# Two adjacency products on one core: half of the natural tiles multiplied with split operands, half in full precision

## The edit

The natural tiles m = 0, 1 of each block still meet e in full precision as weights. The tiles m = 2, 3 become the 512-wide moving operand: ScalarE makes their high part (`n_high`), GpSimd the low part (`n_low`), and the weights are e split into high and low columns (`e_hl`). Their sum arrives as rows in `t_ps`, is copied (`t_copy`) and added to t by four small products per strip (`rows_of_t`). VectorE takes over one of four copies of turned tiles. The last strip's t is kept unsplit (`tF`), and its products take the turned blocks whole, in full precision. To fit, `acc` goes from two banks to one, `HA` from 3 to 2 and `SLOTS` from 13 to 12. The constants on GpSimd are made after e. In stage B the chunks X and Y of a row alternate, and `T0l` moves to GpSimd.

```diff
-SLOTS = 13
+SLOTS = 12
-HA = 3
+HA = 2
+FULL = NU_A - 2 * NB
...
-        chunks += [("X", r, j, j == xs[0], j == xs[-1]) for j in xs]
-        chunks += [("Y", r, j, j == ys[0], j == ys[-1]) for j in ys]
+        row = [((2 * n + 1) / len(xs), ("X", r, j, n == 0, j == xs[-1])) for n, j in enumerate(xs)]
+        row += [((2 * n + 2) / len(ys), ("Y", r, j, n == 0, j == ys[-1])) for n, j in enumerate(ys)]
+        chunks += [chunk for _, chunk in sorted(row, key=lambda c: c[0])]
...
-        acc = phase_a.enter_context(nc.psum_tensor("acc", [P, 2, RB], F32))
+        acc = phase_a.enter_context(nc.psum_tensor("acc", [P, RB], F32))
+        t_ps = phase_a.enter_context(nc.psum_tensor("t_ps", [P, RB], F32))
...
+        def by_act(u):
+            return u % 4 != 1
...
GpSimd:
+            def n_low(s):
+                pool.wait_ge(n_hi_ready, s + 1)
+                if s >= 2:
+                    pool.wait_ge(nat_used, 2 * s - 2)
+                g.tensor_tensor(n_lo[:, s % 2, :, :], nat[:, s % NAT, 2:4, :], f32(n_hi[:, s % 2, :, :]),
+                                ALU.subtract).then_inc(n_lo_ready, 1)
...
ScalarE:
+            def n_high(s):
+                act.wait_ge(nat_in[s % NAT], 16 * (s // NAT + 1))
+                if s >= 2:
+                    act.wait_ge(nat_used, 2 * s - 2)
+                a.activation(n_hi[:, s % 2, :, :], nat[:, s % NAT, 2:4, :], ACT.Copy).then_inc(n_hi_ready, 1)
+            def t_copy(J):
+                act.wait_ge(nat_used, 20 * J + 20)
...
+                a.activation(tS[:, :], t_ps[:, :], ACT.Copy).then_inc(t_copied, 1)
             def t_high(J):
-                act.wait_ge(nat_used, 20 * J + 20)
+                act.wait_ge(t_row, J + 1)
...
                 if p % 20 == 0 and 0 <= p < NU_A:
+                    t_copy(p // 20)
+                if u % 2 == 0 and 2 * LAG <= u < NU_A - 2:
+                    n_high(u // 2 + 1)
+                if p % 20 == 0 and 0 <= p < NU_A:
                     t_high(p // 20)
                 mid_act(u)
-                if 0 <= p + 1 < NU_A and p >= 0:
+                if 0 < p + 1 < FULL:
                     hi_a(p + 1)
-                if 2 * LAG <= u < NU_A:
+                if 2 * LAG <= u < NU_A and by_act(u):
                     turn_copy(u)
...
VectorE:
-                if 0 <= p + 1 < NU_A and p >= 0 and not by_pool(p + 1):
+                if p >= 0 and p + 1 < FULL:
                     lo_a(p + 1)
+                if u < NU_A and not by_act(u):
+                    turn_copy(u)
                 if p % 2 == 0 and 1 <= p // 2 <= NBLK:
                     add(p // 2 - 1)
...
TensorE, turn_pair_a(u):
-                        last = mm(t_of[J % 2][:, k, :], nat[:, s % NAT, m, k * P:(k + 1) * P], evec[:, i * TB + m, :],
-                                  start=i == 0 and k == 0 and m == 0, stop=i == NB - 1 and k == m == TB - 1)
+                        if m < 2:
+                            mm(t_of[J % 2][:, k, :], nat[:, s % NAT, m, k * P:(k + 1) * P], evec[:, 2 * i + m, :],
+                               start=i == 0 and k == 0 and m == 0, stop=False)
+                    if kk == 0 and i == 0 and h == 0 and J:
+                        rows_of_t(J - 1)
                 turned_tile.then_inc(transposed, 1)
...
+                mm(t_ps[:, :], e_hl[:, 2 * i + h, :], n_hi[:, s % 2, h, :], start=i == h == 0, stop=False)
+                mm(t_ps[:, :], e_hl[:, 2 * i + h, :], n_lo[:, s % 2, h, :], start=False,
+                   stop=i == NB - 1 and h == 1).then_inc(nat_used, 1)
+            def rows_of_t(J):
+                pe.wait_ge(t_copied, J + 1)
+                for k in range(TB):
+                    last = mm(t_of[J % 2][:, k, :], tS[:, k * P:(k + 1) * P], r_sum, start=False, stop=k == TB - 1)
+                last.then_inc(t_row, 1)
             def products_a(p):
...
-                if h == 0 and s >= 2:
-                    pe.wait_ge(added, s - 1)
+                if h == 0 and s >= 1:
+                    pe.wait_ge(added, s)
+                if p >= FULL:
+                    pe.wait_ge(t_hi, NB)
+                    for kk in range(2):
+                        k = 2 * h + kk
+                        last = mm(acc[0:D, :], tF[:, k, :], aT[:, slot_of(s), k, :], start=k == 0, stop=k == 3)
+                    last.then_inc(strip_used, 1)
+                    return
```

More of the change, by code:

```diff
@@ L150, in build @@
         RING0 = 6656
-        VW0 = RING0 + SLOTS * 8192
-        TT0 = VW0 + 10240 + NAT * 8192
+        NLO0 = RING0 + SLOTS * 8192
+        VW0 = NLO0 + 8192
+        EHL0 = VW0
+        EV0 = EHL0 + 10240
+        NHI0 = EV0 + 5120
+        TS0 = NHI0 + 8192
+        NAT0 = TS0 + 2048
+        TT0 = NAT0 + NAT * 8192
         HACC0 = TT0 + 4096
@@ L155, in build @@
         LO0 = HI0 + HA * 4096
-        SP0 = LO0 + HR * 4096
-        assert SP0 + 3328 + arena_base <= SBUF_END
+        assert LO0 + HA * 4096 + arena_base <= SBUF_END
         aT = at("aT", RING0, [P, SLOTS, TB, RB])
@@ L167, in build @@
         vw = at("vw", VW0, [P, NT, 2 * P], F32R)
-        evec = at("evec", VW0, [P, NT, D])
-        nat = at("nat", VW0 + 10240, [P, NAT, TB, RB])
+        e_hl = at("e_hl", EHL0, [P, NT // 2, P], F32R)
+        evec = at("evec", EV0, [P, NT // 2, D])
+        e_tmp = at("e_tmp", RING0 + 5 * 8192, [P, NT // 2, D])
+        n_hi = at("n_hi", NHI0, [P, 2, 2, RB], F32R)
+        n_lo = at("n_lo", NLO0, [P, 2, 2, RB], F32R)
+        nat = at("nat", NAT0, [P, NAT, TB, RB])
+        tS = at("tS", TS0, [P, RB])
         tT = at("tT", TT0, [P, 2, TB, P], F32R)
-        sqa = at("sqa", TT0, [P, TB, D])
-        sqb = at("sqb", TT0 + 1024, [P, TB, D])
+        tF = at("tF", TT0 + 2048, [P, TB, D])
+        sqa = at("sqa", VW0 + 40960, [P, TB, D])
+        sqb = at("sqb", VW0 + 41984, [P, TB, D])
         hacc = at("hacc", HACC0, [P, N])
@@ L185, in build @@
         loA = at("loA", LO0, [P, HA, 2, RB], F32R)
-        hiB = at("hiB", HI0 - 4096, [P, HR, 2, RB], F32R)
-        loB = at("loB", LO0, [P, HR, 2, RB], F32R)
+        hiB = at("hiB", VW0 + 45056, [P, HR, 2, RB], F32R)
+        loB = at("loB", HI0, [P, HR, 2, RB], F32R)
         hT = at("hT", HI0, [D, 2, OCT * P])
@@ L192, in build @@
         tmpw = at("tmpw", LO0 + 6144, [P, OCT, D])
[L193 to L196, removed]
+        w_ui = at("w_ui", TS0, [D, 2, D])
+        dg_row = at("dg_row", TS0 + 512, [NT, P])
+        wk = at("wk", TS0 + 1024, [P, 4, D])
+        T0t = at("T0t", VW0 + 43008, [P, 2, TB, D])
         vw_hi, vw_lo = vw[:, :, 0:P], vw[:, :, P:2 * P]
@@ L205, in build @@
         psT = phase_a.enter_context(nc.psum_tensor("psT", [P, 4, RB], F32))
-        acc = phase_a.enter_context(nc.psum_tensor("acc", [P, 2, RB], F32))
+        acc = phase_a.enter_context(nc.psum_tensor("acc", [P, RB], F32))
+        t_ps = phase_a.enter_context(nc.psum_tensor("t_ps", [P, RB], F32))
         t_acc = phase_a.enter_context(nc.psum_tensor("t_acc", [P, 2, RB], F32))
         phase_a.close()
+        with nc.psum_tensor("low", [P, 4, RB], F32):
+            with nc.psum_tensor("turned_ps", [P, 2, RB], F32) as turned_all:
+                pass
         with nc.psum_tensor("below", [P, 6, RB], F32):
@@ L216, in build @@
         w_ps = t_acc[:, 1, :]
-        turned_ps = acc[0:D, :, :]
+        turned_ps = turned_all[0:D, :, :]
         pd_row = psT[:, 0, 0:NT]
@@ L229, in build @@
         h0_t, h0_tc, h0_w, w_scaled, e_ready = (sem(n) for n in ("h0_t", "h0_tc", "h0_w", "w_scaled", "e_ready"))
+        e_hi, e_split, n_hi_ready, n_lo_ready, t_copied, t_row = (
+            sem(n) for n in ("e_hi", "e_split", "n_hi_ready", "n_lo_ready", "t_copied", "t_row"))
         part_ready, part_out, part_in, part_beta = (
             sem(n) for n in ("part_ready", "part_out", "part_in", "part_beta"))
-        transposed, nat_used, turned, hi_ready, lo_ready, lo_pool, strip_used, added = (
-            sem(n) for n in ("transposed", "nat_used", "turned", "hi_ready", "lo_ready", "lo_pool", "strip_used",
+        transposed, nat_used, turned_act, turned_dve, hi_ready, lo_ready, strip_used, added = (
+            sem(n) for n in ("transposed", "nat_used", "turned_act", "turned_dve", "hi_ready", "lo_ready", "strip_used",
                              "added"))
@@ L252, in f32, with wait_turned, slot_of, block_left @@
             return ap.bitcast(F32)
[L254 to L261, removed]
+        def by_act(u):
+            return u % 4 != 1
+        def wait_turned(eng, u):
+            acts = sum(by_act(v) for v in range(u + 1))
+            eng.wait_ge(turned_act, acts)
+            if u >= acts:
+                eng.wait_ge(turned_dve, u + 1 - acts)
+        def slot_of(s):
+            return (s + 6) % SLOTS
+        def block_left(eng, s):
+            if 2 * s >= FULL:
+                eng.wait_ge(strip_used, 2 * s + 2)
+            else:
+                eng.wait_ge(lo_ready, 2 * s + 2)
+            block_stored(eng, s)
         def block_stored(eng, s):
@@ L291, in load_b @@
```

(142 more changed lines are left out.)

12 lines of the change are left out of this document (3 added, 9 removed).

## The computation

```python
h = relu(layernorm(x))
u = par_u[0]*par_u[1] * (diag_u[:, None] * h[:2048] @ W_u) + h[:2048]
i = par_i[0]*par_i[1] * (diag_i[:, None] * h[2048:] @ W_i) + h[2048:]
e = concatenate([u, i])
x = x + layernorm(adj @ (adj.T @ e)) * gamma + beta + h
h = relu(layernorm(x))
# Chebyshev recurrence, K = 4
T0, T1 = h, adj @ h
T2 = 2 * adj @ T1 - T0
T3 = 2 * adj @ T2 - T1
x = x + T0 @ w0 + T1 @ w1 + T2 @ w2 + T3 @ w3 + bias
```

## The kernel as it stood

| what | value |
|---|---|
| time, median of 3 | 1373.23 us (1372.77 to 1374.96) |
| profiled execution, its own time | 1375.25 us |
| its span in the profile | 1373.1 us |
| granted clock of TensorE, mean | 0.975 |
| TensorE busy, whole span | 1285.1 us (94%) |
| TensorE busy in 160 to 610 us (stage A) | 450.0 of 450 us |
| VectorE and ScalarE busy in 160 to 610 us | 213.3 and 272.9 us |
| one block in that stretch (two starts of `hiA`, 404.49 and 407.76 us, are a half-step apart) | 6.54 us |
| TensorE waiting for `loA` of GpSimd, 640 to 735 us | 17.6 us |
| VectorE, one `loB` of stages B to D | 1255 ns |

### One profiled run, no edit

How to read it: one execution, slowest core, us unless ns; L and a number is a source line. 1 busy time by engine, 2 the same in 40 slices (tenths; PEclk the granted TensorE clock), 3 DMA queues, 4 the chain that set the end, 5 groups by cost and what they waited for, 6 DMA issues and landing times.

```text
span 1373.1 us, 20999 instructions
## 1 busy us (share of the span) xinstructions
PE 1285.1 (94%) x8313; PEld 1090.4 (79%) x8313; DVE 883.1 (64%) x918; ACT 882.1 (64%) x976; POOL 112.9 (8%) x125
## 2 busy tenths in 40 slices
PE   5999999999999999999956889899999999999998
PEld 4999999999999999999844566677777777876666
DVE  4114444444444454444458998888877878889997
ACT  2356565656565656565635777777776677778886
POOL 2000000000000000000065221111111200000000
PEclk9899999999999999999977899999999999999999
DMA  5599999999999999999644799999898888999994
GB/s 171 189 416 370 321 324 321 318 327 320 322 322 323 323 323 317 330 320 322 244 188 154 283 389 344 359 355 347 336 339 325 299 329 335 360 369 378 422 420 171
DMA packets 106195, 436.84 MB, mean 318 GB/s; under 512 B 14668, under 2 KB 14708, under 8 KB 66164
## 3 DMA queue, kind: packets, MB, share of 16 engines
q1 hardware_dynamic: 105360, 434.45, 87.3%
q0 software_dynamic: 384, 1.05, 0.2%
q10 hardware_dynamic: 356, 0.02, 0.0%
HBM read 328.01 MB, written 107.48 MB: 317 GB/s over the span
## 4 chain that ended last, share of the span: by engine, by line
PE 76%; DVE 9%; issue 6%; ACT 4%; POOL 2%; DMA 1%; SPq 1%; DVEq 0%; POOLq 0%; ACTq 0%
PE t_acc L788 19%; PE psT L786 13%; PE acc L803 7%; PE accs L882 7%; PE acc L804 6%; DVE loB L713 6%; PE accs L885 6%; PE accs L887 5%; PE accs L886 5%; PE accs L883 5%; ACT hiB L530 3%; DMA nat<-in_adj 1%; PE fin L907 1%; POOL loA L381 1%; PE t_acc L837 1%
## 5 line engine op out<-in xcount | busy, mean ns | idle before, releaser
L713 DVE TENSOR_TENSOR loB<-blkT,hiB 128x1024 fp32r<-128x1024 f32 x420 | 503.8, 1255 | 67.7 <-ACT hiB L530 65.4
L788 PEld LDWEIGHTS t_acc<-evec,nat 128*128 128x128 f32 x3200 | 464.7, 196 | 16.1
L788 PE MATMUL t_acc<-evec,nat 128*128 128x64 f32 x3200 | 470.1, 249 | 0.0
L640 DVE TENSOR_TENSOR loA<-aT,hiA 128x1024 fp32r<-128x1024 f32 x190 | 236.7, 1246 | 348.5 <-ACT hiA L468 348.5
L530 ACT ACTIVATE hiB<-blkT 128x1024 fp32r<-128x1024 f32 x420 | 424.8, 1055 | 50.4 <-PE accs L887 29.5
L786 PE MATMUL psT<-ident,nat 128*128 128x128 f32 x1600 | 448.3, 280 | 1.0 <-DMA nat<-in_adj 0.7
L461 ACT ACTIVATE aT<-psT 128x1024 f32<-128x1024 f32 x200 | 205.0, 1026 | 259.3 <-PE psT L786 259.3
L786 PEld LDWEIGHTS psT<-ident,nat 128*128 128x128 f32 x1600 | 307.8, 192 | 9.9 <-DMA nat<-in_adj 0.9
L882 PE MATMUL accs<-hiB,vw 128*128 128x512 f32 x440 | 196.7, 447 | 25.6 <-DVE loB L713 24.7
L468 ACT ACTIVATE hiA<-aT 128x1024 fp32r<-128x1024 f32 x200 | 209.4, 1048 | 1.9 <-PE acc L804 1.9
L803 PE MATMUL acc<-hiA,tT 128*128 128x512 f32 x400 | 179.2, 448 | 27.0 <-POOL loA L381 23.4
(11 more groups left out here) (101 smaller groups left out, 647.6 us busy)
## 6 DMA issues: line engine op xcount, KB each, us to landing
blkT<-scr SPq DMA_DIRECT2D x210, 1024.0 KB, 6.7
nat<-in_adj SPq DMA_DIRECT2D x100, 1024.0 KB, 9.3
scr<-aT SPq DMA_DIRECT2D x100, 1024.0 KB, 10.9
xin<-in_x SPq DMA_DIRECT2D x5, 256.0 KB, 5.3
pscr<-xin SPq DMA_DIRECT2D x1, 1280.0 KB, 15.0
part<-pscr SPq DMA_DIRECT2D x1, 1280.0 KB, 9.8
result<-outacc POOLq DMA_DIRECT2D x8, 128.0 KB, 5.9
result<-outacc SPq DMA_DIRECT2D x2, 128.0 KB, 2.0
```

Of the source, the lines that this page charges most:

```text
L640: v.tensor_tensor(loA[:, p % HA, :, :], aT[:, s % SLOTS, 2 * h:2 * h + 2, :], f32(hiA[:, p % HA, :, :]), ALU.subtract).then_inc(lo_ready, 1)
L713: v.tensor_tensor(loB[:, b % HR, :, :], blkT[:, slot, 2 * h:2 * h + 2, :], f32(hiB[:, (b + 1) % HR, :, :]), ALU.subtract).then_inc(b_lo, 1)
L788: last = mm(t_of[J % 2][:, k, :], nat[:, s % NAT, m, k * P:(k + 1) * P], evec[:, i * TB + m, :], start=i == 0 and k == 0 and m == 0, stop= ...
```

## A guess before measuring

It took a per-block loop of hi, lo, add and product, in which TensorE waits, as the bound. Terms +81, +11, -9, +9 and -10 us made +82 us, predicting 1455 us, range 1415 to 1485.

## Timing with the edit

The edit cost 23.2% of the run time.

The changed kernel takes 1692.15 us (1691.61 to 1693.02, 4 runs) against 1373.61 us before (4 runs): a ratio of 1.2316, 95% interval 1.23 to 1.2331. The profiled span grew from 1373.1 to 1690.6 us.

| stretch | before | after | difference |
|---|---|---|---|
| span's start to the first product of stage A | 96.4 | 104.8 | +8.4 |
| first product to the last turned tile | 584.5 | 910.1 | +325.6 |
| last turned tile to the first product of stage B | 73.9 | 62.5 | -11.4 |
| stage B to the end | 618.3 | 613.2 | -5.1 |

The account below looks back on a forecast made before the run.

Parts of the forecast that it names:

- The forecast of slower: Whole kernel: new waiting outweighs the saved TensorE time, +82 us to 1455 us; chance of slower 0.91.
- a loop of hi, lo, add and product: Each block of the turning stage: hi 1.05, lo 1.22, add 0.68 us, 3.05 with latency, against 2.05 us of turning.
- the two `hiA` buffers: Loop's start in each block: with two buffers, `hi_a(p+1)` may start only when product p-1 has ended.
- the length of the split: VectorE's low split in each block's loop, taken as 1.22 us.
- forecast at 1.35 us a block: TensorE's mean new wait per block; net of the 0.44 us saved, about 0.9 us in some 89 blocks, +81 us.
- 1.0 us and 0.45 us in every second block: Parts of TensorE's wait: at least 1.0 us from the loop, about 0.45 us from ScalarE's `n_high` copy.
- +81 and +11: Net waiting in some 89 blocks, +81 us; `rows_of_t` and late `t_high` lengthening the loop at strip starts, about +11 us.
- The saved time per half-step: TensorE's turning: four 0.17 us products out, two of 0.23 us in; 0.22 us less, 44 us over 100 blocks.
- The start-up and the first strip: Start-up, where e no longer waits for the constants, and the first strip, which has no products: -9 us.
- The last strip: GpSimd's split goes (17.6 us of waits), but full-precision products take 0.9 us instead of 0.46, with an add between blocks: +9 us.
- From stage B on, where X and Y alternate: Mixing X and Y evens VectorE's 1.25 us per pair against TensorE: -10 us.
- The rival of faster: Splits run far enough ahead that the loop never closes, the gains stand, about 1320 us; chance of faster 0.07.

## Looking back

### Why the direction was right and the size wrong

**The main cause.** The changed kernel lost 318.5 us because of one order on VectorE: with a single `acc` bank the next block's product needs the add of the block before, and that add was issued behind the low split (`lo_a`) of a later half, which waits for ScalarE's high split (`hi_a`). Issuing the add ahead of the split, and nothing else, brought 1692.15 us to 1321.87 us, 52 us below the kernel before. So the closed loop, with all that it draws after it, cost 370 us, and the rest of the change gained 52 us.

**The forecast of slower: right, and for the reason given.** The prediction said that the shrunk buffers close a loop of hi, lo, add and product each block, and that the arithmetic saved on TensorE is lost in it. The trace shows the wait for the add in 89 blocks. The kernel before with both buffers shrunk, and no other part of the change, lost 94.2 us.

**Which buffer: only half right.** The prediction let the two `hiA` buffers, by the product that must free one, start the loop. One `acc` bank alone in the kernel before took 1441.31 us, two `hiA` buffers alone 1374.96 us, against 1374.24 us for the kernel before: the same within the interval. ScalarE works in program order and reaches the high split only after the copy of the turned half, so a third buffer did not free it. The loop had a second entrance that the prediction did not look for. In the changed kernel too the buffer does not set the start: in the block shown the product that frees it is done at 526.77 us, and the high split starts at 527.43 us, behind the new copy `n_high` on ScalarE.

**The step that failed, the length of the split: the wait was forecast at 1.35 us a block and measured at 2.5.** The prediction took VectorE's split at 1.22 us, as measured in the kernel before where GpSimd was idle. In the changed kernel GpSimd's `n_low` runs at the same time, and in most blocks the split takes 2.38 us, ending 1.08 us after `n_low` ends. The Trainium skill, "SBUF — State Buffer", section "Who interferes with whom", states that a VectorE instruction with two SBUF inputs contends with a GpSimd instruction that reads SBUF, that the ports they share are an exclusive lock, and that issue order decides who blocks; the trace agrees, since `n_low` starts first (527.61 us against 528.68) and the split's end follows `n_low`'s end, not its own start. With `n_low` cut to a sixteenth of its columns the split was back at 1.226 us, the wait at 1.5 us a block, and the kernel took 1483.65 us, 208.5 us less. That is inside the forecast range of 1415 to 1485: without the hold the nine strips cost 121.9 us more than before (706.4 us against 584.5), where 92 were forecast, and with it 325.6. (The prediction's own terms for the wait, 1.0 us and 0.45 us in every second block, average 1.23 and not 1.35 us, 11 us in 89 blocks.) The kernel before had a trace of the hold: in its last strip, the only one with splits on GpSimd, VectorE's splits had a mean of 1.388 us beside 1.224 us in the middle of the stage. The prediction did not price it.

**The clock: a term that was missing.** The sum held TensorE's work at 2.05 us a turn and 0.92 us a product, as at full clock. That is what they take at a granted clock of 1.00 (2.04 and 0.93 us). But after most of the waits, 2.4 or 2.8 us long in turn, the granted clock fell: in the block shown it was 0.68 over the product and 0.61 over the turn after it, which cost 1.71 us, and its mean from 160 to 610 us was 0.85. The spacing of the 512-wide matmuls, 0.42 us against 0.23, is the lower level, 1.2 GHz instead of 2.4. The Trainium skill, "TensorE: Matmul & The Clock Gate", section "What's actually happening", says that a gate ahead of the engine passes half or all of the clock's pulses, following how busy the engine has been; the trace agrees in both levels (a granted clock of 0.50 from 532.33 to 535.42 us, of 1.00 from 526.77 to 531.72). With the add moved, the same instructions ran at 1.00, so it is the waiting that costs the clock, not the mix.

**The sum, put right.** In a block of 10.1 us are 5.94 us of work, as forecast (twice 2.04 + 0.93), 2.5 us of wait and, as the rest, about 1.7 us of clock and strip starts. Against 6.5 us that is +3.6 us in 90 blocks, +326 us, where the prediction had +81 and +11. Of the 208.5 us that came back with the small `n_low`, 93 us is waiting (224.7 us against 131.5); no run separates the clock from the rest of what remains.

**The smaller terms.** The saved time per half-step was right: with the add moved, the nine strips took 540.5 us against 584.5 before, 44 us less in 90 blocks. The start-up and the first strip were forecast at -9 us and lost: the first product came 8.4 us later. Turning now starts at 44.4 us instead of 31.6, after the last transpose of h, and TensorE then waits 4.0 us for the second block's `n_low`, which starts at 53.32 us, when GpSimd is through with the constants that it now makes after e (48.60 to 53.36 us), and 4.1 us for nothing that the profile shows. No run separates these. The last strip was forecast at +9 us and gained 11.4: a full-precision 512-wide product takes 0.93 us, as estimated, but the 23.4 us in which TensorE waited for GpSimd's splits there are gone. From stage B on, where X and Y alternate, the kernel gained 5.1 us, half of the 10 forecast; no run has that part alone.

**The rival of faster.** About 1320 us was named for the case that the loop never closes. That is what the kernel takes with the add ahead of the split, 1321.87 us. The 44 us of the blocks are there as forecast; that the sum agrees so well is partly luck, since in that run too the start-up lost 8.6 us instead of gaining 9 and the last strip gained 11.3 instead of losing 9.

### What to carry to other kernels

When a double buffer becomes a single one, list for each in-order engine what stands ahead of the instruction that frees it; a short release (0.68 us here) queued behind a long operation with waits of its own costs the whole queue, and issuing it first can give the second buffer's worth back. Take an operation's time from a stretch in which the other engines do what they will do after the change: VectorE's split took 1.22 us alone and 2.38 us beside GpSimd here. A wait of TensorE that comes back in every block can cost its clock too (1.7 us beside 2.9 us of wait in the block shown), and is to be priced with it.

### What the runs showed of the hardware

- A `tensor_tensor` on GpSimd of 128 x 1024 (2.37 us) holds a `tensor_tensor` of VectorE with both operands in SBUF until 1.08 us after its own end, when it started first (89 blocks of the changed kernel, 1.08 to 1.09 us).
- A wait of TensorE in every block does not always cost its clock: in the kernel before with the smaller buffers (one `acc` bank, two `hiA` buffers; 0.88 us a block) the granted clock stayed 1.00 from 160 to 610 us; with 1.5 us on average, in the changed kernel with `n_low` cut to a sixteenth, it was 0.98, and with 2.5 us, in the changed kernel itself, 0.85. Nor does each wait do so: in the changed kernel the block from 205.38 to 213.95 us, after a wait of 2.4 us, kept 1.00.
